# The transposed chunk of x is kept in one of three buffers from the convolution to the gate, two chunks on

## The chip, the cores and the metric

One core of one Trainium2 chip runs the kernel. The metric is device microseconds of one execution, as the median of several runs. A profiled execution gives the rows below; its times are microseconds (us) unless marked ns. PE is TensorE's matrix products, PEld its weight loads, DVE is VectorE, ACT ScalarE, POOL GpSimd and SP SyncE, which issues every DMA of this kernel; SPq is its queue.

## The reference

`x` has 4 sequences of 1024 tokens with 512 numbers each, all float32. What is computed, cut to the core:

```
xr, gate = split(x @ W_in.T)                     # 512 -> 2 x 1024
xr = xr + t_emb                                  # one row per sequence
xc = silu(causal_conv(xr, 4 taps) + b_conv)
xn = layernorm(xc) * ln_g + ln_b
Bm, Cm, dt = split(xn @ W_xproj.T)               # 3 x 16
dt = tanh(dt @ W_dt.T + b_dt) * 0.01
Ad = 1 - dt * tanh(A_log);  Bd = Bm * min(norm(xn), 1)
for each token:                                  # h: 16 states x 1024 channels
    h = clip(h * Ad + outer(Bd, xn), -10, 10);  y = Cm @ h
out = x + ((y + D * xn) * silu(gate)) @ W_out.T
```

## The kernel before

**Chunks.** The 1024 steps are worked through in 32 chunks (`NCH`) of 32 steps (`T`); a chunk holds 128 tokens, 32 steps of 4 sequences. Each engine has a program of its own, written out by hand, and they meet through semaphores; no planner orders anything.

**The scan.** VectorE runs the recurrence: for each step one instruction makes `w` from the state `g`, the decay `par` and the input term in the bank `xb` (L1119), and a second one clips `w` into the next `g` (L1124). The input terms come from TensorE: `bring_pair` (L400) writes pair p, the terms of steps 2p and 2p + 1, into two of four banks, and waits until the steps that read these banks before are done (`x_used`). Between the scan's instructions VectorE also does small pieces of the statistics of a later chunk (`between`).

**The front of a later chunk.** While chunk k is scanned, the chunks ahead are prepared. `x_in` is loaded four chunks ahead of use; at step 3 of chunk k TensorE transposes it into the bank `a_bank` (`x_transpose(k, A_XT)`, L391), ScalarE copies it out as `x_t` (`x_out`, L776), and TensorE multiplies `x_t` with the first half of `W_in` (`in_quad`, steps 5 to 8 and 14 to 17): that is the input of the convolution of chunk k + 3. For the gate of chunk k + 1 the same rows of x are loaded a second time into `x_gin` (two chunks later, at the end of SP's part of a chunk, L350), transposed again at step 6 (`x_transpose(k, A_XG)`), copied out as `x_g` (`x_gate_out`, L783) and multiplied with the second half of `W_in` at steps 23 to 31 (`GATE0_AT`, `GATE1_AT`).

**Places in the bank.** `a_bank` and `b_bank` are used in a fixed order; `job_a` and `job_b` number the uses, eight of `a_bank` per chunk, and these numbers are what the semaphores `a_full` and `a_free` are waited for.

**ScalarE** goes through its list in `one` (L889): y rows, tokens of the chunk (`tokens_out`), statistics (`raw_copy`), `x_out`, `deviation`, y out of the transposes, `x_gate_out`, `normed` (the activation `x_tok`, L797, which waits for VectorE's `shift`, L999), then the taps of the convolution, and so on. GpSimd takes over from `normed` (L252), does the convolution's additions and the gating.

**SP** issues per chunk 16 loads `xs` and 16 loads `uw` within the core, the load of `x_res`, the store of a result, the load of `x_in` and the load of `x_gin`, in this order.

**The loop.** `chunks` (L200) writes chunks -3 to 2 and the last ones straight, and turns twelve times over a body of two chunks, since most buffers alternate between two. It is used for TensorE, ScalarE, GpSimd and SP. VectorE's program is written out straight for all 32 chunks (L1128). The start, chunks -3 to -1, has functions of its own (`chunk_zero`, `chunk_one`, `chunk_two`).

Of the kernel before, what the change touches and what calls it, by code (L numbers as in the profile page):

```python
# [13 lines left out]
T = 32  # L14
# [32 lines left out]
A_TOK1, A_XT, A_XG, A_BK0, A_SEL, A_BK1, A_GATE0, A_UT = range(8)  # L47
# [3 lines left out]
def job_a(k, place):  # L51

    if isinstance(k, int):
        if k == -3:
            return 0
        if k == -2:
            return 4 if place == A_UT else 1 + (A_XT, A_TOK1).index(place)
        if k == -1:
            return 3 if place == A_SEL else 5 + (A_TOK1, A_XT, A_XG, A_BK0, A_BK1, A_GATE0, A_UT).index(place)
        if k == NCH - 3:  # L60
            return 8 * k + 12 + (A_TOK1, A_XG, A_BK0, A_SEL, A_BK1, A_GATE0, A_UT).index(place)
        if k == NCH - 2:
            return 8 * k + 11 + (A_XG, A_BK0, A_SEL, A_BK1, A_GATE0).index(place)
    return k * 8 + (12 + place)
# [18 lines left out]
def build(nc, x, vec, w_in, w_out, w_bc, w_dtx, w_dt, nvec, sel, ident, perm, mask, out):  # L83
    with ExitStack() as ctx:
# [6 lines left out]
        def sem(name):  # L91
# [25 lines left out]
        x_gin = sb("x_gin", [P, DM])  # L117
        x_t = sb("x_t", [P, KC, TOK])
        x_g = sb("x_g", [P, KC, TOK])
# [55 lines left out]
        x_loaded, xg_loaded, res_loaded, uw_loaded, stored = (  # L175
            sem(n) for n in ("x_loaded", "xg_loaded", "res_loaded", "uw_loaded", "stored"))
        xs_loaded = [sem(f"xs_{n}_loaded") for n in ("hi", "mid", "lo")]
        a_full, a_free, b_full, b_free, o_full = (sem(n) for n in ("a_full", "a_free", "b_full", "b_free", "o_full"))
        xt_ready, xg_ready, silu_done = (sem(n) for n in ("xt_ready", "xg_ready", "silu_done"))
# [20 lines left out]
        def chunks(eng, one):  # L200

            first = 3
            for k in range(-3, first):
                one(k, k % 2)
            turns = (NCH - 4 - first) // 2
            with eng.Fori(0, turns) as i:
                one(i * 2 + first, first % 2)
                one(i * 2 + (first + 1), (first + 1) % 2)
            for k in range(first + 2 * turns, NCH + 1):
                one(k, k % 2)  # L210

# [61 lines left out]
        def _(sp):  # L273
# [34 lines left out]
            def one(k, kp):  # L308
                np_ = (kp + 1) % 2
                front1, front2a, front2b = has(k, -3, NCH - 4), has(k, -2, NCH - 3), has(k, -1, NCH - 2)  # L310
# [9 lines left out]
                turned_g = val(job_a(k, A_XG) + 1) if front2b else None  # L320
                at_back, at_prev, at_gate, at_next = val((k - 2) * T), val((k - 1) * T), val((k + 2) * T), val((k + 4) * T)
                if front2b:
                    if has(k, 0, NCH):
                        sp.wait_ge(x_bc, pairs)
                    if at(k, -1):
                        sp.wait_ge(uw_zero, 2)
                    for ready, part in ((hi_ready, 0), (mid_ready, 1), (lo_ready, 2)):
                        for h in range(2):
                            sp.wait_ge(ready, by_h[h])
                            x_rows(np_, h, part)  # L330
                    sp.wait_ge(u_out, k2)
                    u_blocks(np_)
                if has(k, 1, NCH):
                    if has(k, 2, NCH):
                        sp.wait_ge(out_ready, k1)
                    sp.dma_start(x_res[:, :], x[:, bass.ds(at_prev, T), :]).then_inc(res_loaded, DMA)
                if has(k, 2, NCH):
                    if has(k, 3, NCH):
                        sp.wait_ge(stored, stored_before)
                    sp.dma_start(out[:, bass.ds(at_back, T), :], o_sb[kp][:, :]).then_inc(stored, DMA)  # L340
                if has(k, -3, NCH - 5):
                    sp.wait_ge(a_full, turned)
                    sp.dma_start(x_in[:, :], x[:, bass.ds(at_next, T), :]).then_inc(x_loaded, DMA)
                if at(k, -3):
                    for dst, src in ((w_in_s[:, :, DI:2 * DI], w_in_rows[:, :, DI:2 * DI]), (w_out_s[:, :, :], w_out)):
                        sp.dma_start(dst, src).then_inc(late_loaded, DMA)
                if front2a:
                    if front2b:
                        sp.wait_ge(a_full, turned_g)
                    sp.dma_start(x_gin[:, :], x[:, bass.ds(at_gate, T), :]).then_inc(xg_loaded, DMA)  # L350
# [9 lines left out]
        def _(pe):  # L360
# [20 lines left out]
            def x_transpose(k, place):  # L381

                open_a(k, place)
                if at(k, -3):
                    pe.wait_ge(vecs_loaded, VECS * DMA)
                if place == A_XT:
                    pe.wait_ge(x_loaded, (k + 4) * DMA)
                else:
                    pe.wait_ge(xg_loaded, (k + 2) * DMA)
                for c in range(KC):  # L390
                    mm = pe.transpose(a_bank[:, TOK * c:TOK * c + TOK], (x_in if place == A_XT else x_gin)[:, P * c:P * c + P],  # L391
                                      ident_s[:, :])
                mm.then_inc(a_full, 1)
# [100 lines left out]
            def project_in(bank, full, quad):  # L494

                for s in range(4):
                    in_quad(bank, full, x_t, quad, 0, s)
# [21 lines left out]
            def chunk_zero():  # L519

                x_transpose(-3, A_XT)
# [3 lines left out]
                project_in(b_bank, b_full, 0)  # L525
# [5 lines left out]
                project_in(y_ps, early_full[1], 1)  # L531
                x_transpose(-2, A_XT)
                weight_sums()

            def chunk_one():
# [6 lines left out]
                project_in(xb[0], early_full[0], 0)  # L542
                project_in(xb[1], early_full[1], 1)
# [3 lines left out]
            def chunk_two():  # L547
# [4 lines left out]
                x_transpose(-1, A_XT)  # L552
                x_transpose(-1, A_XG)
                open_b(-1, B_XR0)
                pe.wait_ge(xt_ready, 3)
                project_in(b_bank, b_full, 0)
                to_channels(-1, 0, 0)
                pe.wait_ge(early_free[1], 1)
                project_in(y_ps, early_full[1], 1)
# [3 lines left out]
                pe.wait_ge(xg_ready, 1)  # L563
                for s in range(4):
                    in_quad(a_bank, a_full, x_g, 0, DI, s)
# [7 lines left out]
                for s in range(4):  # L573
                    in_quad(b_bank, b_full, x_g, 1, DI, s)
                turn_u(-1)

            def one(k, kp):
# [9 lines left out]
                np_ = (kp + 1) % 2  # L587
                scan, back = has(k, 0, NCH - 1), has(k, 1, NCH)
                front1, front2a, front2b = has(k, 0, NCH - 4), has(k, 0, NCH - 3), has(k, 0, NCH - 2)
                for t in range(T):  # L590
# [18 lines left out]
                    if t == 3 and front1:  # L609
                        x_transpose(k, A_XT)  # L610
                    if t == 4 and back:
                        y_turn(k - 1, 1)
                    if t == 6 and front2b:
                        x_transpose(k, A_XG)
                    if t in XR0_AT and front1:
# [4 lines left out]
                        in_quad(b_bank, b_full, x_t, 0, 0, s)  # L620
# [4 lines left out]
                    if t in XR1_AT and front1:  # L625
# [3 lines left out]
                        in_quad(b_bank, b_full, x_t, 1, 0, s)  # L629
# [4 lines left out]
                    if t in GATE0_AT and front2b:  # L634
                        s = GATE0_AT.index(t)
                        if s == 0:
                            open_a(k, A_GATE0)
                            pe.wait_ge(xg_ready, k + 2)
                        in_quad(a_bank, a_full, x_g, 0, DI, s)
                    if t == 27 and scan:  # L640
                        y_turn(k, 0)
                    for s in range(4):
                        if GATE1_AT[s] == t and front2b:
                            if s == 0:
                                open_b(k, B_GATE1)
                            in_quad(b_bank, b_full, x_g, 1, DI, s)
# [3 lines left out]
            chunks(pe, one)  # L650
# [3 lines left out]
        def _(act):  # L654
# [177 lines left out]
            def chunk_zero():  # L832

                x_out(-3)
# [8 lines left out]
                x_out(-2)  # L843
# [23 lines left out]
            def chunk_two():  # L867
# [4 lines left out]
                x_out(k)  # L872
                deviation(k)
                x_gate_out(k)
# [14 lines left out]
            def one(k, kp):  # L889
# [17 lines left out]
                if front1:  # L907
                    x_out(k)
# [4 lines left out]
                if front2b:  # L913
                    x_gate_out(k)
# [34 lines left out]
            chunks(act, one)  # L949
# [305 lines left out]
```

## Time and profile before

| | |
|---|---|
| runs of the kernel | 1508.59, 1508.63, 1512.89 us; median 1508.63 |
| the profiled execution | 1509.88 us, its span 1508.1 us |
| TensorE's mean granted clock | 0.975 of full speed |
| packets of DMA | 159,936, 110.46 MB |

The span reaches from the first to the last instruction; what lies around it is the difference to the execution's own time. A row of the timeline gives start, duration, engine, line, operation and, in brackets, how long the engine was idle before it and what ended that. A row of a group gives count, total busy time, mean ns of one, and after the bar the idle time just before them with its releasers.

### The profile page before, as it was taken

To read this page: it belongs to the slowest core of one execution; us is meant where nothing else is said; L and a number is where in the kernel's file an instruction comes from. 1 tells how busy PE (TensorE), PEld (TensorE's weight loads), DVE (VectorE), ACT (ScalarE), POOL (GpSimd) and SP (SyncE) were. 2 spreads that over 40 slices of the span, in tenths; PEclk is the share of its full clock that TensorE was granted. 3 is DMA by queue.
4 is the path that set the end of the run, shared out by engine and by line. 5 is a ranking of instruction groups with operands and counts; after the bars stand their busy time and mean duration, and the time that the engine had idled before them with its cause. 6 is when DMAs were issued, how large, how long until landed. Compare 5 with 4: busy or idle time off the path is not lost.

```text
span 1508.1 us, 31050 instructions
## 1 busy us (share of the span) xinstructions
PE 1427.5 (95%) x9824; PEld 874.9 (58%) x9824; DVE 1385.9 (92%) x2540; ACT 974.1 (65%) x2439; POOL 897.8 (60%) x777
## 2 busy tenths in 40 slices
PE   6589999999999999999999999999999999998884
PEld 6565655566566555666655566665655656654331
DVE  4599999999999999999999999999999999999993
ACT  4776676776667677666677766667677666764100
POOL 2145666667666766766676676666666766674112
PEclk8899999999999999999999999999999999999986
DMA  6333233333332333333322333333333333322300
GB/s 212 69 62 72 65 70 71 77 72 74 82 77 67 69 72 81 66 81 81 68 68 67 84 72 73 83 69 69 68 79 73 72 83 75 69 64 67 74 13 21
DMA packets 159936, 110.46 MB, mean 73 GB/s; under 512 B 74864, under 2 KB 142704, under 8 KB 159744
## 3 DMA queue, kind: packets, MB, share of 16 engines
q1 hardware_dynamic: 159872, 109.73, 32.5%
q8 instruction: 25, 0.41, 0.1%
q14 instruction: 39, 0.32, 0.1%
HBM read 32.10 MB, written 8.39 MB: 27 GB/s over the span
## 4 chain that ended last, share of the span: by engine, by line
DVE 79%; PE 9%; issue 9%; ACT 1%; POOL 1%; DMA 0%; POOLq 0%; SPq 0%; DVEq 0%; ACTq 0%
DVE w L1119 42%; DVE g L1124 32%; PE b_bank L375 2%; PE xb L400 1%; PE y_ps L415 1%; PE o_ps L438 1%; PE a_bank L375 1%; DVE u L1019 1%; PE o_ps L452 1%; ACT taps L716 1%; DVE var L989 0%; PE o_ps L514 0%; DVE bcd_part L1005 0%; DMA vec_s<-vec_d 0%; DVE var L993 0%
## 5 line engine op out<-in xcount | busy, mean ns | idle before, releaser
L1119 DVE SCALAR_TENSOR_TENSOR w<-g,par,xb 128x512 f32<-128x512 f32 x1024 | 765.0, 747 | 37.2 <-PE xb L400 1.4
L1124 DVE TENSOR_SCALAR g<-w 128x512 f32<-128x512 f32 x1024 | 541.8, 529 | 25.8
L415 PE MATMUL y_ps<-g,cw 128*32 128x512 f32 x2048 | 277.1, 613 | 8.3 <-DVE g L1124 6.4
L438 PE MATMUL o_ps<-w_out_s,yg 128*128 128x512 f32 x512 | 273.0, 628 | 3.4 <-POOL yg L1157 3.4
L716 ACT ACTIVATE taps<-b_bank,vec_s 128x128 f32<-128x128 f32 x960 | 254.2, 413 | 25.0 <-PE b_bank L375 24.9
L375 PEld LDWEIGHTS b_bank<-x_t,w_in_s 128*128 128x128 f32 x1920 | 230.6, 192 | 47.1 <-issue 44.9
L375 PE MATMUL b_bank<-x_t,w_in_s 128*128 128x128 f32 x1920 | 252.3, 280 | 0.7 <-ACT taps L716 0.7
L400 PE MATMUL xb<-xs,uw 64*128 64x512 bf16 x1024 | 225.8, 438 | 24.3 <-DVE w L1119 23.7
L234 POOL TENSOR_TENSOR cv<-taps 128x512 f32<-128x512 f32 x61 | 73.2, 1199 | 273.6 <-ACT xc L709 214.4
L1149 POOL TENSOR_TENSOR y_sum<-y_sum,d_xn 128x512 f32<-128x512 f32 x64 | 92.1, 1439 | 170.1 <-ACT y_sum L686 170.1
L400 PEld LDWEIGHTS xb<-xs,uw 64*128 64x128 bf16 x1024 | 73.5, 140 | 186.1 <-DVE w L1119 95.9
L237 POOL TENSOR_TENSOR cv<-cv,taps 128x512 f32<-128x512 f32 x122 | 155.0, 1271 | 9.6
L375 PEld LDWEIGHTS a_bank<-x_g,w_in_s 128*128 128x128 f32 x1024 | 126.3, 195 | 50.2 <-issue 49.5
L375 PE MATMUL a_bank<-x_g,w_in_s 128*128 128x128 f32 x1024 | 138.5, 285 | 2.3 <-issue 1.9
L375 PEld LDWEIGHTS b_bank<-x_g,w_in_s 128*128 128x128 f32 x1024 | 119.0, 191 | 33.2 <-issue 33.2
L438 PEld LDWEIGHTS o_ps<-w_out_s,yg 128*128 128x128 f32 x512 | 81.6, 193 | 92.0 <-issue 88.2
L375 PE MATMUL b_bank<-x_g,w_in_s 128*128 128x128 f32 x1024 | 131.0, 281 | 0.0
L252 POOL TENSOR_TENSOR x_tok<-x_tok,g_row 128x512 f32<-128x512 f32 x60 | 88.2, 1470 | 54.2 <-ACT x_tok L797 54.2
L709 ACT ACTIVATE xc<-cv 128x512 f32<-128x512 f32 x61 | 69.1, 1133 | 70.7 <-POOLq L245 70.4
L797 ACT ACTIVATE x_tok<-x_tok,shift,rstd 128x512 f32<-128x512 f32 x64 | 48.7, 807 | 71.6 <-DVE shift L999 71.4
L1157 POOL TENSOR_TENSOR yg<-y_sum,gate 128x512 f32<-128x512 f32 x64 | 84.4, 1319 | 12.2 <-POOL y_sum L1149 8.4
L254 POOL TENSOR_TENSOR x_tok<-x_tok,b_row 128x512 f32<-128x512 f32 x60 | 80.4, 1339 | 4.7
(117 smaller groups left out, 1687.0 us busy)
## 6 DMA issues: line engine op xcount, KB each, us to landing
xs<-parts SPq DMA_DIRECT2D x512, 128.0 KB
x_in<-x_d SPq DMA_DIRECT2D x32, 256.0 KB
x_gin<-x_d SPq DMA_DIRECT2D x32, 256.0 KB
uw<-u_turned SPq DMA_DIRECT2D x512, 4.0 KB
x_res<-x_d SPq DMA_DIRECT2D x32, 256.0 KB
out_d<-o_sb SPq DMA_DIRECT2D x32, 256.0 KB
w_in_s<-w_in_d SPq DMA_DIRECT2D x4, 512.0 KB, 7.8
w_in_s<-w_in_d SPq DMA_DIRECT2D x1, 2048.0 KB, 15.6
```

What stands on the lines that cost most here:

```text
L237: eng.tensor_tensor(rows, rows, tp[:, :, tap, :, tap:tap + T], ALU.add).then_inc(step, 1)
L252: eng.tensor_tensor(x_tok[kp][h][:, :], x_tok[kp][h][:, :], g_row[:, h, :], ALU.mult).then_inc(ln_step, 1)
L254: eng.tensor_tensor(x_tok[kp][h][:, :], x_tok[kp][h][:, :], b_row[:, h, :], ALU.add).then_inc(x_ready, 1)
L375: mm = pe.matmul(bank[:, TOK * s:TOK * s + TOK], w_in_s[:, c, col0 + chan(jh):col0 + chan(jh) + P], src[:, c, :], start=(c == 0), stop=(c ...
L400: mm = pe.matmul(xb[(2 * p + r) % XB][:, :], uw[kp][64 * r:64 * r + 64, :, p], xs[kp][64 * r:64 * r + 64, p, :], start=True, stop=True)
L415: mm = pe.matmul(y_ps[32 * c:32 * c + 32, :], cw[grp][:, 32 * s:32 * s + 32], g[:, t % RING, :], start=(r == 0), stop=(r == 3), tile_posit ...
L438: mm = pe.matmul(o_ps[:, :], yg[:, B * jh:B * jh + B, :], w_out_s[:, jh, :], start=(jh == 0), stop=(jh == NT - 1))
L716: last = act.activation(taps[quad][:, d, tap, :, HIST:HIST + T], bank[:, TOK * d:TOK * d + TOK].rearrange("p (b t) -> p b t", b=B), ACT.Co ...
L1119: dve.scalar_tensor_tensor(out=w[:, :], in0=g[:, (t - 1) % RING, :], scalar=par[kp][:, 0, t:t + 1], in1=xb[t % XB][:, :], op0=ALU.mult, op ...
L1124: dve.tensor_scalar(g[:, t % RING, :], w[:, :], LIM, -LIM, ALU.min, ALU.max).then_inc(clipped, 1)
L1149: pool.tensor_tensor(y_sum[:, :, :], y_sum[:, :, :], d_xn[kp][:, :, :].rearrange("p a (b t) -> p (a b) t", t=T)[:, :, sl], ALU.add).then_i ...
L1157: pool.tensor_tensor(yg[:, :, sl], y_sum[:, :, :], gate[kp][:, :, :].rearrange("p a (b t) -> p (a b) t", t=T)[:, :, sl], ALU.mult).then_in ...
```

## The change

The second load of x for the gate, its transposes and its copy are taken out. `x_t` becomes three buffers. The copy of chunk k goes to buffer k mod 3, and the gate's products, which run two chunks after the copy of the same rows, read buffer (k + 1) mod 3. `a_bank` has seven uses per chunk instead of eight. Since a chunk's buffers now depend on k mod 2 and on k mod 3, TensorE and ScalarE go through the chunks with a new `chunks_by_six`: chunks -3 to 2 straight, a body of six chunks turned over four times, the last six chunks straight. GpSimd and SP keep the loop of two. The weights, the products and everything behind them are the same. The diff without the declarations, the numbers of `job_a` and the same edits in the start's functions:

```diff
@@ -44,7 +44,7 @@
 V_BCONV, V_G, V_B, V_D, V_TEMB, V_ALL = TAPS, TAPS + 1, TAPS + 2, TAPS + 3, TAPS + 4, TAPS + 4 + B
-A_TOK1, A_XT, A_XG, A_BK0, A_SEL, A_BK1, A_GATE0, A_UT = range(8)
+A_TOK1, A_XT, A_BK0, A_SEL, A_BK1, A_GATE0, A_UT = range(7)
 B_TOK0, B_XR0, B_XR1, B_GATE1 = range(4)
...
@@ -114,9 +114,8 @@
         x_in = sb("x_in", [P, DM])
-        x_gin = sb("x_gin", [P, DM])
-        x_t = sb("x_t", [P, KC, TOK])
-        x_g = sb("x_g", [P, KC, TOK])
+
+        x_t = [sb(f"x_t{i}", [P, KC, TOK]) for i in range(3)]
         taps = [sb(f"taps{q}", [P, 4, TAPS, B, HIST + T]) for q in range(2)]
         cv = sb("cv", [P, 512])
         xc = sb("xc", [P, NT, TOK])
...
@@ -208,6 +206,18 @@
                 one(i * 2 + (first + 1), (first + 1) % 2)
             for k in range(first + 2 * turns, NCH + 1):
                 one(k, k % 2)
+
+        def chunks_by_six(eng, one):
+
+            first = 3
+            for k in range(-3, first):
+                one(k, k % 2, k % 3)
+            turns = (NCH - 4 - first) // 6
+            with eng.Fori(0, turns) as i:
+                for n in range(first, first + 6):
+                    one(i * 6 + n, n % 2, n % 3)
+            for k in range(first + 6 * turns, NCH + 1):
+                one(k, k % 2, k % 3)
         def at(k, which):
...
@@ -344,10 +353,6 @@
                 if at(k, -3):
                     for dst, src in ((w_in_s[:, :, DI:2 * DI], w_in_rows[:, :, DI:2 * DI]), (w_out_s[:, :, :], w_out)):
                         sp.dma_start(dst, src).then_inc(late_loaded, DMA)
-                if front2a:
-                    if front2b:
-                        sp.wait_ge(a_full, turned_g)
-                    sp.dma_start(x_gin[:, :], x[:, bass.ds(at_gate, T), :]).then_inc(xg_loaded, DMA)
             chunks(sp, one)
             sp.wait_ge(stored, DMA * (NCH - 1))
...
@@ -378,18 +383,14 @@
                 if s == 3:
                     mm.then_inc(full, 1)
-            def x_transpose(k, place):
-
-                open_a(k, place)
+            def x_transpose(k):
+
+                open_a(k, A_XT)
                 if at(k, -3):
                     pe.wait_ge(vecs_loaded, VECS * DMA)
-                if place == A_XT:
-                    pe.wait_ge(x_loaded, (k + 4) * DMA)
-                else:
-                    pe.wait_ge(xg_loaded, (k + 2) * DMA)
+                pe.wait_ge(x_loaded, (k + 4) * DMA)
                 for c in range(KC):
-                    mm = pe.transpose(a_bank[:, TOK * c:TOK * c + TOK], (x_in if place == A_XT else x_gin)[:, P * c:P * c + P],
-                                      ident_s[:, :])
+                    mm = pe.transpose(a_bank[:, TOK * c:TOK * c + TOK], x_in[:, P * c:P * c + P], ident_s[:, :])
                 mm.then_inc(a_full, 1)
             def bring_pair(k, kp, p):
...
@@ -584,7 +583,7 @@
                 if at(k, -1):
                     chunk_two()
                     return
-                np_ = (kp + 1) % 2
+                np_, n3 = (kp + 1) % 2, (k3 + 1) % 3
                 scan, back = has(k, 0, NCH - 1), has(k, 1, NCH)
                 front1, front2a, front2b = has(k, 0, NCH - 4), has(k, 0, NCH - 3), has(k, 0, NCH - 2)
                 for t in range(T):
...
@@ -607,17 +606,15 @@
                     if t == 2 and front2a:
                         raw_stats(k)
                     if t == 3 and front1:
-                        x_transpose(k, A_XT)
+                        x_transpose(k)
                     if t == 4 and back:
                         y_turn(k - 1, 1)
-                    if t == 6 and front2b:
-                        x_transpose(k, A_XG)
                     if t in XR0_AT and front1:
                         s = XR0_AT.index(t)
                         if s == 0:
                             open_b(k, B_XR0)
                             pe.wait_ge(xt_ready, k + 4)
-                        in_quad(b_bank, b_full, x_t, 0, 0, s)
+                        in_quad(b_bank, b_full, x_t[k3], 0, 0, s)
                     if t == 11 and front2b:
                         to_channels(k, np_, 0)
                     if t == 16 and front2b:
...
@@ -635,19 +632,18 @@
                         s = GATE0_AT.index(t)
                         if s == 0:
                             open_a(k, A_GATE0)
-                            pe.wait_ge(xg_ready, k + 2)
-                        in_quad(a_bank, a_full, x_g, 0, DI, s)
+                        in_quad(a_bank, a_full, x_t[n3], 0, DI, s)
                     if t == 27 and scan:
                         y_turn(k, 0)
                     for s in range(4):
                         if GATE1_AT[s] == t and front2b:
                             if s == 0:
                                 open_b(k, B_GATE1)
-                            in_quad(b_bank, b_full, x_g, 1, DI, s)
+                            in_quad(b_bank, b_full, x_t[n3], 1, DI, s)
                     if t == 31 and front2a:
                         turn_u(k)
-            chunks(pe, one)
+            chunks_by_six(pe, one)
         @block.scalar
...
@@ -770,18 +766,11 @@
                 act.wait_ge(raw_full, k + 3)
                 act.activation(raw[:, :], o_ps[:, 0:KIND + 1], ACT.Copy).then_inc(raw_out, 1)
-            def x_out(k):
+            def x_out(k, k3):
                 act.wait_ge(a_full, job_a(k, A_XT) + 1)
-                act.activation(x_t[:, :, :].rearrange("p a b -> p (a b)"), a_bank[:, :], ACT.Copy).then_inc(xt_ready, 1)
+                act.activation(x_t[k3][:, :, :].rearrange("p a b -> p (a b)"), a_bank[:, :], ACT.Copy).then_inc(xt_ready, 1)
                 act.wait_ge(xt_ready, k + 4)
-                act.sem_inc(a_free, 1)
-
-            def x_gate_out(k):
-
-                act.wait_ge(a_full, job_a(k, A_XG) + 1)
-                act.activation(x_g[:, :, :].rearrange("p a b -> p (a b)"), a_bank[:, :], ACT.Copy).then_inc(xg_ready, 1)
-                act.wait_ge(xg_ready, k + 2)
                 act.sem_inc(a_free, 1)
             def deviation(k):
...
@@ -869,9 +858,8 @@
                 k, kp = -1, 1
                 tokens_out(k, kp)
                 raw_copy(k)
-                x_out(k)
+                x_out(k, 2)
                 deviation(k)
-                x_gate_out(k)
                 normed(k, kp)
                 high(k, kp, 0)
                 taps_of(k, 0)
...
@@ -905,13 +893,11 @@
                     tokens_out(k, kp)
                     raw_copy(k)
                 if front1:
-                    x_out(k)
+                    x_out(k, k3)
                 if front2a:
                     deviation(k)
                 if back:
                     turned_out(k - 1, 1)
-                if front2b:
-                    x_gate_out(k)
                 if front2a:
                     normed(k, kp)
                 if front1:
...
@@ -946,7 +932,7 @@
                 if front2b:
                     gates(k, 1, np_)
-            chunks(act, one)
+            chunks_by_six(act, one)
         @block.vector
```

## Rows read from the trace of the kernel before

**Rows 1.** The page: span, engines, scan instruction | idle before, releaser.

```profile
span 1508.1 us, 31050 instructions
...
PE 1427.5 (95%) x9824; PEld 874.9 (58%) x9824; DVE 1385.9 (92%) x2540; ACT 974.1 (65%) x2439; POOL 897.8 (60%) x777
...
L1119 DVE SCALAR_TENSOR_TENSOR w<-g,par,xb 128x512 f32<-128x512 f32 x1024 | 765.0, 747 | 37.2 <-PE xb L400 1.4
```

**Rows 2.** Groups by line on VectorE, 200 to 1400 us.

```profile
L1119 DVE SCALAR_TENSOR_TENSOR w<-g,par,xb 128x512 f32<-128x512 f32 x880 | 657.4, 747 | 30.8
L1124 DVE TENSOR_SCALAR g<-w 128x512 f32<-128x512 f32 x880 | 466.4, 530 | 21.7
```

**Rows 3.** Busy time by stretch: length, then PE, PEld, DVE, ACT, POOL.

```profile
395.90:439.60 43.70, 43.70 (x309) 26.82 (x307) 41.76 (x77) 30.67 (x78) 29.12 (x26) 1.00 0.34 74
```

**Rows 4.** Timeline of TensorE, one chunk of the loop.

```profile
393.81 0.22 PE L491 MATMUL a_bank<-ident_b,u_parts 128*128 128x128 bf16 x1
...
393.96 0.44 PE L400 MATMUL xb<-xs,uw 64*128 64x512 bf16 x2
...
402.46 0.66 PE L391 MATMUL a_bank<-ident_s,x_gin 128*128 128x128 f32 x4
...
410.02 0.15 PEld L400 LDWEIGHTS xb<-xs,uw 64*128 64x128 bf16 x2 [0.76 <-DVE w L1119]
```

**Rows 5.** Timeline of VectorE, the same chunk.

```profile
396.57 0.75 DVE L1119 SCALAR_TENSOR_TENSOR w<-g,par,xb 128x512 f32<-128x512 f32 x1
...
406.01 0.15 DVE L999 TENSOR_TENSOR shift<-raw,rstd 128x1 f32<-128x1 f32 x1
```

**Rows 6.** Timeline of ScalarE, the same chunk.

```profile
395.54 0.60 ACT L677 ACTIVATE y_row<-y_ps 128x512 f32<-128x512 f32 x1 [0.19 <-PE y_ps L415]
...
403.15 0.60 ACT L783 ACTIVATE x_g<-a_bank 128x512 f32<-128x512 f32 x1 [0.30 <-PE a_bank L391]
...
406.19 1.52 ACT L797 ACTIVATE x_tok<-x_tok,shift,rstd 128x512 f32<-128x512 f32 x2 [2.44 <-DVE shift L999]
```

**Rows 7.** Timeline of SP's queue, the same chunk.

```profile
391.23 10.73 SPq L295 DMA_DIRECT2D xs<-parts  x16
...
420.10 0.66 SPq L350 DMA_DIRECT2D x_gin<-x_d  x1
...
434.85 5.24 SPq L295 DMA_DIRECT2D xs<-parts  x8
```

**Rows 8.** Timeline of TensorE at the start.

```profile
79.82 6.24 PE L375 MATMUL a_bank<-x_g,w_in_s 128*128 128x128 f32 x32 [1.87 <-issue]
...
90.18 0.44 PE L400 MATMUL xb<-xs,uw 64*128 64x512 bf16 x2
```

**Rows 9.** Timeline of ScalarE at the start.

```profile
67.77 0.58 ACT L783 ACTIVATE x_g<-a_bank 128x512 f32<-128x512 f32 x1
...
68.53 1.52 ACT L797 ACTIVATE x_tok<-x_tok,shift,rstd 128x512 f32<-128x512 f32 x2 [0.18 <-ACT x_g L783]
...
78.60 1.12 ACT L736 ACTIVATE d_xn<-a_bank,vec_s 128x128 f32<-128x128 f32 x4
```

**Rows 10.** Timeline of VectorE at the start.

```profile
68.09 0.16 DVE L999 TENSOR_TENSOR shift<-raw,rstd 128x1 f32<-128x1 f32 x1
...
90.73 0.75 DVE L1119 SCALAR_TENSOR_TENSOR w<-g,par,xb 128x512 f32<-128x512 f32 x1 [1.35 <-PE xb L400]
```

**Rows 11.** DMA: span; 90 to 177; 300 to 1265 us; landings at start.

```profile
q8 instruction: 25, 0.41, 0.1%
...
q8 instruction: 5, 0.08, 0.4%
...
q14 instruction: 17, 0.14, 0.1%
...
ident_s<-ident_d SPq DMA_DIRECT2D x1, 64.0 KB, 2.9
...
vec_s<-vec_d SPq DMA_DIRECT2D x1, 48.0 KB, 5.8
```

More of the change, by code:

```diff
@@ L58, in job_a @@
         if k == -1:
-            return 3 if place == A_SEL else 5 + (A_TOK1, A_XT, A_XG, A_BK0, A_BK1, A_GATE0, A_UT).index(place)
+            return 3 if place == A_SEL else 5 + (A_TOK1, A_XT, A_BK0, A_BK1, A_GATE0, A_UT).index(place)
         if k == NCH - 3:
-            return 8 * k + 12 + (A_TOK1, A_XG, A_BK0, A_SEL, A_BK1, A_GATE0, A_UT).index(place)
+            return 7 * k + 11 + (A_TOK1, A_BK0, A_SEL, A_BK1, A_GATE0, A_UT).index(place)
         if k == NCH - 2:
-            return 8 * k + 11 + (A_XG, A_BK0, A_SEL, A_BK1, A_GATE0).index(place)
-    return k * 8 + (12 + place)
+            return 7 * k + 10 + (A_BK0, A_SEL, A_BK1, A_GATE0).index(place)
+    return k * 7 + (11 + place)
 def job_b(k, place):
@@ L174, in build @@
         early_full, early_free = ([sem(f"{n}{q}") for q in range(2)] for n in ("early_full", "early_free"))
-        x_loaded, xg_loaded, res_loaded, uw_loaded, stored = (
-            sem(n) for n in ("x_loaded", "xg_loaded", "res_loaded", "uw_loaded", "stored"))
+        x_loaded, res_loaded, uw_loaded, stored = (sem(n) for n in ("x_loaded", "res_loaded", "uw_loaded", "stored"))
         xs_loaded = [sem(f"xs_{n}_loaded") for n in ("hi", "mid", "lo")]
         a_full, a_free, b_full, b_free, o_full = (sem(n) for n in ("a_full", "a_free", "b_full", "b_free", "o_full"))
-        xt_ready, xg_ready, silu_done = (sem(n) for n in ("xt_ready", "xg_ready", "silu_done"))
+        xt_ready, silu_done = (sem(n) for n in ("xt_ready", "silu_done"))
         taps_free, conv_step, conv_done = ([sem(f"{n}{q}") for q in range(2)] for n in ("taps_free", "conv_step", "conv_done"))
@@ L309, in one @@
                 np_ = (kp + 1) % 2
-                front1, front2a, front2b = has(k, -3, NCH - 4), has(k, -2, NCH - 3), has(k, -1, NCH - 2)
+                front1, front2b = has(k, -3, NCH - 4), has(k, -1, NCH - 2)
                 def val(v):
@@ L319, in one @@
                 turned = val(job_a(k, A_XT) + 1) if front1 else None
-                turned_g = val(job_a(k, A_XG) + 1) if front2b else None
-                at_back, at_prev, at_gate, at_next = val((k - 2) * T), val((k - 1) * T), val((k + 2) * T), val((k + 4) * T)
+                at_back, at_prev, at_next = val((k - 2) * T), val((k - 1) * T), val((k + 4) * T)
                 if front2b:
@@ L492, in turn_u, with project_in @@
                           start=True, stop=True).then_inc(a_full, 1)
-            def project_in(bank, full, quad):
+            def project_in(bank, full, src, quad):
                 for s in range(4):
-                    in_quad(bank, full, x_t, quad, 0, s)
+                    in_quad(bank, full, src, quad, 0, s)
             def channel_rows():
@@ L519, in chunk_zero @@
             def chunk_zero():
-                x_transpose(-3, A_XT)
+                x_transpose(-3)
                 channel_rows()
@@ L524, in chunk_zero @@
                 pe.wait_ge(first_loaded, FIRST * DMA)
-                project_in(b_bank, b_full, 0)
+                project_in(b_bank, b_full, x_t[0], 0)
                 pe.wait_ge(proj_loaded, PROJ * DMA)
@@ L530, in chunk_zero @@
                 pe.wait_ge(second_loaded, SECOND * DMA)
-                project_in(y_ps, early_full[1], 1)
-                x_transpose(-2, A_XT)
+                project_in(y_ps, early_full[1], x_t[0], 1)
+                x_transpose(-2)
                 weight_sums()
@@ L541, in chunk_one @@
                 pe.wait_ge(rows_ready, 4)
-                project_in(xb[0], early_full[0], 0)
-                project_in(xb[1], early_full[1], 1)
+                project_in(xb[0], early_full[0], x_t[1], 0)
+                project_in(xb[1], early_full[1], x_t[1], 1)
                 select(-1, 0)
@@ L551, in chunk_two @@
                 raw_stats(-1)
-                x_transpose(-1, A_XT)
-                x_transpose(-1, A_XG)
+                x_transpose(-1)
                 open_b(-1, B_XR0)
                 pe.wait_ge(xt_ready, 3)
-                project_in(b_bank, b_full, 0)
+                project_in(b_bank, b_full, x_t[2], 0)
                 to_channels(-1, 0, 0)
                 pe.wait_ge(early_free[1], 1)
-                project_in(y_ps, early_full[1], 1)
+                project_in(y_ps, early_full[1], x_t[2], 1)
                 to_channels(-1, 0, 1)
@@ L562, in chunk_two @@
                 open_a(-1, A_GATE0)
-                pe.wait_ge(xg_ready, 1)
                 for s in range(4):
-                    in_quad(a_bank, a_full, x_g, 0, DI, s)
+                    in_quad(a_bank, a_full, x_t[0], 0, DI, s)
                 pe.wait_ge(early_free[0], 1)
@@ L573, in chunk_two, with one @@
                 for s in range(4):
-                    in_quad(b_bank, b_full, x_g, 1, DI, s)
+                    in_quad(b_bank, b_full, x_t[0], 1, DI, s)
                 turn_u(-1)
-            def one(k, kp):
+            def one(k, kp, k3):
                 if at(k, -3):
@@ L628, in one @@
                             open_b(k, B_XR1)
-                        in_quad(b_bank, b_full, x_t, 1, 0, s)
+                        in_quad(b_bank, b_full, x_t[k3], 1, 0, s)
                     if t == 18 and front2b:
@@ L637, in one @@
                             open_a(k, A_GATE0)
-                            pe.wait_ge(xg_ready, k + 2)
-                        in_quad(a_bank, a_full, x_g, 0, DI, s)
+                        in_quad(a_bank, a_full, x_t[n3], 0, DI, s)
                     if t == 27 and scan:
@@ L832, in chunk_zero @@
             def chunk_zero():
-                x_out(-3)
+                x_out(-3, 0)
                 channel_rows()
@@ L842, in chunk_zero @@
                 tap_products(-3, 1, y_ps, early_free[1], 0, 2)
-                x_out(-2)
+                x_out(-2, 1)
                 tap_products(-3, 1, y_ps, early_free[1], 2, 4)
@@ L887, in chunk_two, with one @@
                 gates(k, 1, 0)
-            def one(k, kp):
+            def one(k, kp, k3):
                 if at(k, -3):
```

1 line of the change is left out of this document (removed).

## The prediction

> **What bounds the kernel now.** I read the page of the profile first for the shares: TensorE is counted busy 95% of the span and VectorE 92% [rows 1], so the page alone doesn't say which of the two sets the time. The groups by line settle it. Between 200 and 1400 us the two instructions of the scan, 880 of each, show idle time of 30.8 and 21.7 us before them, 35 and 25 ns apiece, and neither row names a releaser: VectorE waits there for no other engine, and the gaps are its own hand-over from `w` to `g` and back [rows 2]. Over the whole span just 1.4 us of its scan waits are put down to TensorE [rows 1]. The table by stretches says the same: in a chunk of 43.70 us VectorE is busy 41.76, and 64 gaps of 30 ns account for the rest [rows 3]. So the scan sets the pace from about 90 us on, and TensorE, ScalarE and the queue keep up, however busy they look.
>
> How closely TensorE keeps up is read from the timeline of one chunk. Pair 1 of the chunk that begins at 393.8 us comes at 393.96 and takes 0.44, so it is there at 394.40 [rows 4]; the third scan step, the first that needs it, begins at 396.57 [rows 5]. With 0.11 us from a pair's end to the step that it releases (90.18 plus 0.44 to 90.73, the one place where that wait decides [rows 8, 10]), TensorE's lead at a chunk's start is 396.57 - 394.40 - 0.11 = 2.06 us. Later in the chunk, at 410.02, TensorE itself waits 0.76 us for VectorE [rows 4]. Its 95% is therefore no bound, but its lead is only about 2 us.
>
> **The second transposes and their copy, in the loop.** Four transposes go, 0.66 us at 402.46 [rows 4]: 32 times 0.66 is 21 us of TensorE. What follows them starts earlier until the first wait for VectorE at 410.02, which then grows from 0.76 to about 1.3 us. Gain on the scan: 0. The copy `x_g` of 0.60 us goes from ScalarE, 19 us in all; behind it ScalarE idles 2.44 us until VectorE's `shift` (the copy ends at 403.75, the next activation begins at 406.19) [rows 6]. The next activation moves by 0. GpSimd and all of ScalarE behind it hang on that activation, so their phase against VectorE, and with it what they disturb there, stays too.
>
> **The second load.** One 256 KB load per chunk goes from SP's queue, issued at 420.10 in 0.66 us as the last thing of SP's chunk; the queue then rests until 434.85 [rows 7]. Its wait for the second transposes goes as well, and the next `xs` load waits for the scan, not for this. Gain 0; without that rest it would be worth the 0.66 us of issue per chunk.
>
> **A longer life of `x_t`.** No wait is added. The copy that overwrites a buffer waits for transposes which stand behind the gate products of that buffer in TensorE's own order. The products that read `x_t[n3]` read memory written two chunks earlier. Cost 0.
>
> **The start.** Here a piece of the change does lie on the path. The third scan step waits 1.35 us for pair 1 [rows 10]. Pair 1 (90.18) stands behind the 64 gate products of the start, the first of which begins at 79.82 [rows 8]; it waits for the copies `d_xn` on ScalarE, 78.60 plus 1.12 [rows 9]. Going back through ScalarE one comes to `x_tok` at 68.53, which began when the copy `x_g` (67.77 plus 0.58) had ended, while `shift` was ready at 68.09 plus 0.16 = 68.25 [rows 9, 10]. Without `x_g` it begins about 0.03 us behind `shift` (406.01 plus 0.15 against 406.19 in the loop [rows 5, 6]), at 68.28: 68.53 - 68.28 = 0.25 us earlier. I take -0.25 us. Bounds: 0, if something else in that chain is due at the same moment; -1.35, the whole wait, if those products, whose first 32 take 6.24 us [rows 8], came out faster. Nothing in the edit gives TensorE more work ahead of them, so I stay near 0.
>
> **The loop of six.** The three buffers need the chunk's number modulo 3 and its parity, so TensorE and ScalarE now turn over six chunks, four times, instead of two chunks, twelve times. TensorE's waits and instructions per chunk are otherwise as before. What differs is code. The queue q8 brought 5 packets of instructions, 0.08 MB, in the two straight chunks from 90 to 177 us [rows 11]; I take q8 for TensorE's, whose 309 products and 307 weight loads are most of a chunk's instructions [rows 3]. Between 300 and 1265 us q8 brought nothing: the answer lists q14 alone [rows 11]. So a loop of two chunks, five packets of 16 KB, is fetched once and held. At the chunk that begins at 393.8 us, a new turn, the product before the jump starts at 393.81 and pair 1 at 393.96, with no idle time [rows 4]: a jump to held code costs nothing that can be seen. Six chunks are 15 packets, 240 KB. The trace shows nothing of that size held, and no jump to code that isn't held. The cost is 0 below, if it is held. Otherwise each of the three jumps back waits for one load. The nearest rows: a 64 KB load of the start lands 2.9 us after issue, a 48 KB one behind others after 5.8 [rows 11]. I take 2.9, since an instruction packet is smaller than either and has a queue of its own, and keep 5.8 for the upper bound, since `xs` loads are being issued at that moment (10.73 us of them from 391.23 [rows 7]). What hides it is TensorE's lead of 2.06: the scan loses 2.9 - 2.06 = 0.84 us at a jump, three times 2.5 us; at 5.8 it is 3.74, three times 11.2. ScalarE's own jump falls together with this: its first copy of the chunk, 395.54, waits for TensorE anyway [rows 6], so I add nothing for it. Its waits for TensorE also hide it. What is late next is pair 2 and the statistics; they move with the scan's own delay and cost no second time.
>
> The Trainium skill, "Runtime: NRT & Kernel Launch", section "Instruction fetch mechanics", speaks against the change here: it says a taken branch whose target lies outside a window of two pages has to wait for a DMA of that page, and it gives TensorE's instruction memory as 128 KiB in pages of 16 KiB. By the first statement the present loop, five pages long, would stall at each of its turns, and this trace shows no gap at 393.96; by the second the present body fits and one of six chunks doesn't, with which the trace agrees as far as it goes. By that memory size the sum below is unchanged; if such a branch cost nothing, it would be 2.5 us less.
>
> **Sum.** 1509.88 (span 1508.1 and 1.8 around it) - 0.25 + 2.5 = 1512.1 us for an execution like the profiled one. That one lay 1.25 us above the median of the runs, 1508.63; on the median: 1510.9, so 1511.
>
> **Rivals.** First, *the code is held, or the fetch ends within the lead*: 1508.63 - 0.25 = 1508.4. For it: every jump in the trace is free. Against it: straight code was fetched continually at this size.
> Second, *the fetch is slow*, on the other side, slower: at 5.8 us 1508.63 - 0.25 + 11.2 = 1519.6. Measurement can tell about 0.3%, 4.5 us, from no change; this point is passed when a fetch takes more than 2.06 + (4.5 + 0.25) / 3 = 3.6 us, only 0.7 above my value. For it: the `xs` burst at the same moment. Against it: the 2.9 us row.
> Third, *TensorE is the bound after all*: 31 chunks times 0.66 us less, 1508.6 - 20.5 = 1488. For it: busy 95%. Against it: no scan step of the loop names TensorE as releaser, and TensorE waits for VectorE in the chunk.
>
> **How the numbers follow.** Fetch not held and below 3.6 us: 0.50, my forecast. Held or hidden: 0.17. Slow fetch: 0.28. TensorE or something near it on the path: 0.05. Slower by over 0.3% is that third chance, 0.28; faster the last, 0.05; the rest 0.67. The range goes from 1507, below the held case, whose own start may give a little over 1 us, to 1518, which takes in fetches up to 5.3 us; beyond it I leave some 0.1 above and 0.07 below.
>
> **What the profile after would show.** Scan rows of 747 and 530 ns with no idle put down to others, except three places near 481, 743 and 1005 us (chunks 9, 15, 21), where the third step waits 0.5 to 1.5 us for pair 1. q8 with some 80 packets (the present 25 [rows 11], 10 for four more bodies, three turns of 15) if the code isn't held, about 35 if it is. TensorE's waits for VectorE up by 0.5 us a chunk, ScalarE's wait for `shift` at 3 us. The third scan step's wait at the start shorter by 0.25. I'd be wrong if a wait shows in every chunk, if the jumps cost more than 1.5 us each, or if VectorE's own instructions change their duration.

## The result, and the profile after

The changed kernel takes 1518.76 us (median of 4, 1517.9 to 1521.18), the kernel before, beside it, 1509.2 us: ratio 1.0058, 95% interval 1.004 to 1.0076. It is slower, and by more than the 4.5 us that I had set as the bound. The forecast named "no change" as likeliest; what happened is the rival on the slower side, a jump back that isn't hidden, though not where I had put it.

The page of the profiled execution (1521.18 us) first; in a group's row the last part is the idle time before it.

```profile
span 1519.4 us, 30439 instructions
...
PE 1424.2 (94%) x9696; PEld 865.8 (57%) x9696; DVE 1388.6 (91%) x2540; ACT 954.8 (63%) x2407; POOL 896.5 (59%) x777
...
q8 instruction: 86, 1.41, 0.4%
q14 instruction: 64, 0.52, 0.1%
...
L1105 DVE SCALAR_TENSOR_TENSOR w<-g,par,xb 128x512 f32<-128x512 f32 x1024 | 765.1, 747 | 37.8 <-PE xb L401 2.1
...
L786 ACT ACTIVATE x_tok<-x_tok,shift,rstd 128x512 f32<-128x512 f32 x64 | 48.6, 807 | 99.1 <-DVE shift L985 99.1
```

ScalarE's busy time fell by 19 us and TensorE has 128 products fewer, as forecast, and a scan instruction still takes 747 ns [rows 1]. Instruction packets on q8 went from 25 to 86 [rows 11]. The span grew by 11.3 us. To see where, take from VectorE's timeline the start of each chunk's first scan instruction (every 32nd of the 1024, counted from chunk 0); the differences are the chunks' lengths in us:

```
chunk                     8      9      10     14     15     16     20     21     22
before                    43.74  43.64  43.72  43.75  43.63  43.75  43.75  43.65  43.76
after                     43.76  46.60  43.77  43.79  46.68  43.76  43.76  47.07  44.24
after, both straight      43.67  43.60  43.67  43.66  43.57  43.69  43.71  43.59  43.69
after, ScalarE straight   43.67  44.98  43.67  43.70  44.96  43.70  43.69  45.35  44.09
after, TensorE straight   43.78  47.88  44.31  43.78  47.40  44.33  43.77  47.34  44.21
before, ScalarE by six    43.77  47.31  43.54  43.48  48.67  43.52  43.47  48.30  43.54
```

The first two lines answer it (the others belong to the experiments). Chunk 1 begins 0.42 us later than before, at 132.59 against 132.17. Chunks 9, 15 and 21, those behind the three jumps, are longer by 2.96, 3.05 and 3.42 us, 9.4 in all; chunk 22 adds 0.5 and chunk 29, near the end, 0.9. The other chunks behind chunk 0 stand within 0.3 us of before, those inside the loop mostly within 0.05. The 0.9 of chunk 29 isn't of the jumps: with both programs straight this chunk takes 44.53 us too.

What happens at such a jump is seen on ScalarE's timeline:

```profile
482.32 0.60 ACT L699 ACTIVATE gate<-b_bank 128x512 f32<-128x512 f32 x1 [0.24 <-ACT u_turned L807]
488.00 0.60 ACT L673 ACTIVATE y_row<-y_ps 128x512 f32<-128x512 f32 x1 [5.08 <-issue]
...
490.67 0.25 ACT L767 ACTIVATE raw<-o_ps 128x81 f32<-128x81 f32 x1
```

on TensorE's:

```profile
481.47 0.22 PE L492 MATMUL a_bank<-ident_b,u_parts 128*128 128x128 bf16 x1
483.61 0.44 PE L401 MATMUL xb<-xs,uw 64*128 64x512 bf16 x2 [1.92 <-DVE w L1105]
```

and on VectorE's, where what is bracketed is the scan's loss:

```profile
487.70 0.75 DVE L1105 SCALAR_TENSOR_TENSOR w<-g,par,xb 128x512 f32<-128x512 f32 x1 [0.67 <-PE xb L401]
...
490.96 0.28 DVE L975 TENSOR_SCALAR var<-raw,square 128x1 f32<-128x1 f32 x1 [1.27 <-ACT raw L767]
...
493.71 1.51 DVE L1110 TENSOR_SCALAR g<-w 128x512 f32<-128x512 f32 x1
```

`gate` is the last instruction of ScalarE's body, `y_row` the first of the next turn. Between them lie 5.08 us in which ScalarE waits for nothing that the profile shows; at the other two jumps it is 5.16 and 5.21. In the kernel before, `y_row` came 0.19 us behind [rows 6]. The packets of the queue q14 fit a wait for code: one begins at 485.61, takes 0.70 us and ends 1.7 us ahead of `y_row`, and in the kernel before q14 brings none from 482.9 to 501 us. The statistics `raw` come so late that VectorE, which does a piece of them between two scan steps, stands still for 1.27 us, and for 1.98 and 2.02 at the other two jumps; this is the largest loss at each of them.

TensorE's gap is 1.92 us (the releaser named in its row is not the one: that step had ended). Pair 1 is then there at 484.05, just before the third scan step at 484.22, so this pair held up nothing. The 0.67 us are pair 2, whose products begin at 486.94. TensorE's table by stretches (length, PE, PEld, DVE, ACT, POOL, granted clock, DMA) shows half clock, 1.2 GHz, ahead of it:

```profile
482.00:484.00 2.00, 0.39 (x5) 0.17 (x6) 1.90 (x4) 0.68 (x2) 1.90 (x2) 1.00 0.55 110
484.00:486.00 2.00, 2.00 (x15) 1.10 (x14) 1.90 (x4) 0.00 (x0) 1.78 (x2) 0.71 0.62 117
486.00:488.00 2.00, 2.00 (x9) 1.23 (x8) 1.30 (x3) 0.00 (x1) 0.05 (x1) 0.50 0.55 118
```

The eight transposes there, four and four, take 1.12 and 1.06 us; with the clock full, in the second experiment, they take 0.66 and 0.60. So the 0.67 us may well be TensorE's jump too, by way of the clock, though pair 1 was in time. It doesn't go so each time: in chunk 15 TensorE pauses for 1.94 us and once more for 1.44, the clock stays full and no pair is late. In chunk 21 the clock falls behind the second pause, of 1.61 us, and then a pair is late by 1.09. What decides that isn't shown. The third loss, at 493.71, is a clip of 1.51 us where [rows 2] give a mean of 530 ns; it falls together with GpSimd's first instruction after a pause (493.67).

### The profile page after: what moved, and what is told of

Its sections match the earlier page's. It is cut to its first block, busy times and chain, and to the rows that moved or that the text cites. A ratio compares the mean times of both kernels' runs of the same rounds, so it can differ in the third digit from the quotient of the medians.

```text
span 1519.4 us, 30439 instructions
## 1 busy us (share of the span) xinstructions
PE 1424.2 (94%) x9696; PEld 865.8 (57%) x9696; DVE 1388.6 (91%) x2540; ACT 954.8 (63%) x2407; POOL 896.5 (59%) x777
## 4 chain that ended last, share of the span: by engine, by line
DVE 76%; PE 12%; issue 9%; ACT 2%; POOL 1%; DMA 0%; ACTq 0%; POOLq 0%; SPq 0%; DVEq 0%
DVE w L1105 40%; DVE g L1110 31%; PE b_bank L380 3%; PE xb L401 2%; PE y_ps L416 1%; PE a_bank L380 1%; PE o_ps L439 1%; DVE u L1005 1%; PE o_ps L453 1%; ACT taps L712 1%; DVE var L975 0%; PE o_ps L515 0%; DMA vec_s<-vec_d 0%; DVE bcd_part L991 0%; DVE var L979 0%
## 5 line engine op out<-in xcount | busy, mean ns | idle before, releaser
L380 PEld LDWEIGHTS b_bank<-x_t,w_in_s 128*128 128x128 f32 x2944 | 351.6, 193 | 87.7 <-issue 85.8
L380 PE MATMUL b_bank<-x_t,w_in_s 128*128 128x128 f32 x2944 | 388.6, 282 | 1.1 <-ACT x_t L772 0.8
L380 PEld LDWEIGHTS a_bank<-x_t,w_in_s 128*128 128x128 f32 x1024 | 125.5, 194 | 50.2 <-issue 49.5
L380 PE MATMUL a_bank<-x_t,w_in_s 128*128 128x128 f32 x1024 | 137.7, 284 | 2.4 <-ACT d_xn L732 2.4
L786 ACT ACTIVATE x_tok<-x_tok,shift,rstd 128x512 f32<-128x512 f32 x64 | 48.6, 807 | 99.1 <-DVE shift L985 99.1
L416 PEld LDWEIGHTS y_ps<-g,cw 128*32 128x32 f32 x2048 | 41.0, 108 | 77.5 <-issue 43.8
L732 ACT ACTIVATE d_xn<-a_bank,vec_s 128x128 f32<-128x128 f32 x256 | 76.1, 426 | 8.9 <-PE a_bank L485 8.9
```

The costliest lines, as they stand in the source:

```text
L380: mm = pe.matmul(bank[:, TOK * s:TOK * s + TOK], w_in_s[:, c, col0 + chan(jh):col0 + chan(jh) + P], src[:, c, :], start=(c == 0), stop=(c ...
L416: mm = pe.matmul(y_ps[32 * c:32 * c + 32, :], cw[grp][:, 32 * s:32 * s + 32], g[:, t % RING, :], start=(r == 0), stop=(r == 3), tile_posit ...
```

## The experiments

In the expectations "the kernel before" is the original one, measured on the same chip: 1510.17 us beside the first four, 1510.94 beside the others.

**Both programs straight.** Edit, the same for TensorE and ScalarE:

```diff
+        def chunks_straight(eng, one):
+            for k in range(-3, NCH + 1):
+                one(k, k % 2, k % 3)
...
-            chunks_by_six(pe, one)
+            chunks_straight(pe, one)
...
-            chunks_by_six(act, one)
+            chunks_straight(act, one)
```

> The changed kernel, with TensorE's and ScalarE's programs written out straight, no loop on either. If the 9 to 11 us lie in the three jumps back: 1508 to 1510 us, ratio to the kernel before 0.999 to 1.001, all chunks at 43.4 to 43.8 us. If the change's own work costs (buffers, phase of GpSimd against VectorE): still about 1518.

1508.01 us, ratio 0.9986 (0.9976 to 0.9996). With all of the changed work in place and no jump, the loss is gone and a little more. So the changed work costs nothing; the loops do.

**Only ScalarE straight.** The edit above for `act` alone.

> The changed kernel with only ScalarE's program straight; TensorE still turns over six chunks and jumps back three times. If ScalarE's jump is the loss (idle 5.1 us behind it, the statistics late) and TensorE's 1.9 us lie within its lead: 1508 to 1510.5, no waits of VectorE near 481, 743 and 1005 us. If TensorE's jump is the loss, as my prediction had it: still 1515 to 1519.

1514.16 us, ratio 1.0034 (1.0021 to 1.0048): about half of the loss is left, which neither theory had. The three chunks are 1.4 to 1.8 us longer than straight ones, yet VectorE waits for nobody in the first two of them. TensorE's gap is there, and pair 1 is still in time for the third step (481.13 against 481.24):

```profile
480.69 0.44 PE L406 MATMUL xb<-xs,uw 64*128 64x512 bf16 x2 [1.88 <-DVE w L1110]
```

Compared instruction by instruction with the same chunk of the straight kernel, VectorE loses in two places: `shift`, one number per partition, takes 1.23 us instead of 0.15, and one clip 1.30 instead of 0.70. VectorE's row, then GpSimd's, then the same two instructions in the straight kernel:

```profile
490.49 1.23 DVE L990 TENSOR_TENSOR shift<-raw,rstd 128x1 f32<-128x1 f32 x1
```

```profile
490.37 1.34 POOL L1148 TENSOR_TENSOR yg<-y_sum,gate 128x512 f32<-128x512 f32 x1
```

```profile
491.97 0.15 DVE L990 TENSOR_TENSOR shift<-raw,rstd 128x1 f32<-128x1 f32 x1
```

```profile
490.40 1.35 POOL L1148 TENSOR_TENSOR yg<-y_sum,gate 128x512 f32<-128x512 f32 x1
```

A GpSimd instruction had begun 0.12 us ahead of `shift`, and `shift` ended when that one did (491.72 against 491.71). In the straight kernel `shift` began 0.22 us after that instruction of GpSimd had ended, and lost nothing. Chunk 15 shows the same two losses. So TensorE's jump leaves pair 1 in time, and still costs: ScalarE and GpSimd, which hang on TensorE, fall on other places of the scan. That this is the cause is read from these coincidences; no run moved GpSimd alone. In chunk 21 three waits come before `shift`, 0.57 and 0.28 us for pairs and 0.59 for `raw`, behind a stretch in which the granted clock was 0.60 and 0.55. The Trainium skill, "SBUF — State Buffer", section "SBUF: two separate sides", says that VectorE and GpSimd share a pair of ports, and that the instruction which starts first holds it to its end, where a VectorE instruction with two inputs in SBUF meets one of GpSimd that reads SBUF, among other cases. The end of `shift` in these rows agrees.

**Only TensorE straight.** The edit for `pe` alone.

> The changed kernel with only TensorE's program straight; ScalarE still turns over six chunks. If ScalarE's jump is the loss: 1515 to 1519, with chunks 9, 15 and 21 some 2.5 to 3 us longer. If TensorE's jump is the loss: 1508 to 1510.5.

1522.63 us, ratio 1.0083 (1.0069 to 1.0097), above the 1515 to 1519 expected. ScalarE's jump alone costs the whole loss. In the profiled executions its three chunks lose more (4.2, 3.8 and 3.7 us) than with both jumps; the two ratios don't settle that, as their intervals overlap. TensorE's timeline and the table by stretches show where it goes:

```profile
482.29 2.01 PE L458 MATMUL o_ps<-w_all,xc 128*128 128x81 f32 x16
487.68 1.11 PE L398 MATMUL a_bank<-ident_s,x_in 128*128 128x128 f32 x4 [3.38 <-ACTq L763]
...
489.31 1.94 PE L421 MATMUL y_ps<-g,cw 128*32 128x512 f32 x8
```

```profile
484.00:486.00 2.00, 0.30 (x3) 0.15 (x2) 1.90 (x4) 0.00 (x0) 0.00 (x0) 1.00 0.55 123
486.00:488.00 2.00, 0.32 (x2) 0.32 (x3) 0.95 (x2) 1.99 (x5) 0.00 (x0) 0.63 0.56 114
488.00:490.00 2.00, 2.00 (x10) 0.74 (x12) 1.04 (x4) 1.89 (x7) 0.00 (x0) 0.50 0.56 120
490.00:492.00 2.00, 2.00 (x12) 0.83 (x5) 1.93 (x5) 1.11 (x2) 0.00 (x0) 0.50 0.56 117
492.00:494.00 2.00, 2.00 (x12) 1.71 (x10) 0.14 (x1) 0.60 (x1) 1.00 (x1) 0.66 0.54 173
```

and VectorE's timeline what comes of it:

```profile
488.96 0.27 DVE L980 TENSOR_SCALAR var<-raw,square 128x1 f32<-128x1 f32 x1 [1.98 <-ACT raw L772]
494.23 0.75 DVE L1110 SCALAR_TENSOR_TENSOR w<-g,par,xb 128x512 f32<-128x512 f32 x1 [2.09 <-PE xb L406]
```

TensorE isn't late itself here; it stands still for 3.38 us for the bank that ScalarE has yet to copy out. Late in the pause its clock falls to half, for 6.8 us in all by these rows, and eight products of the contraction that take 1.06 us in an undisturbed chunk take 1.94. Now pairs come late too: 1.98 us lost to the statistics and 2.09 to a pair. In the changed kernel, where TensorE jumps as well, it pauses for less at a time: 1.92 us in chunk 9, 1.94 and 1.44 in chunk 15, 1.81 and 1.61 in chunk 21.

**The kernel before, ScalarE alone by six.**

```diff
+        def chunks_by_n(eng, one):
+            first, n = 3, 6
...
+            with eng.Fori(0, turns) as i:
+                for m in range(first, first + n):
+                    one(i * n + m, m % 2)
...
-            chunks(act, one)
+            chunks_by_n(act, one)
```

> The kernel before, with its second load, transposes and copy, and ScalarE alone turning over six chunks. If ScalarE's jump is the loss, whatever the work: 1515 to 1519, three chunks 2.5 to 3 us longer. If the loss needs the changed work: 1508 to 1510.

1522.97 us, ratio 1.0083 (1.0069 to 1.0096), the three chunks 3.7 to 5.0 us longer, again more than expected: besides 1.9 to 3.3 us for the statistics each loses 1.1 to 1.2 to a pair. The loss needs nothing of the change but the length of ScalarE's loop.

**The jump announced.** The changed kernel, loops of six kept:

```diff
-            with eng.Fori(0, turns) as i:
+            with nc.Fori(0, turns, engines=bass.OrderedEngineSet([eng.engine]), hint_back_edge=True) as i:
```

```profile
481.61 0.60 ACT L673 ACTIVATE y_row<-y_ps 128x512 f32<-128x512 f32 x1 [0.28 <-PE y_ps L416]
```

```profile
479.88 0.22 PE L492 MATMUL a_bank<-ident_b,u_parts 128*128 128x128 bf16 x1
480.03 0.43 PE L401 MATMUL xb<-xs,uw 64*128 64x512 bf16 x2
```

q8 still brings 84 packets. The same jumps to the same code, fetched as often, cost nothing that can be measured when the code is asked for ahead. The loss is the wait for code.

**The kernel before, both straight.** The edit of the first experiment in the kernel before.

> The kernel before, with TensorE's and ScalarE's programs straight, nothing else changed. The changed kernel written so had chunks of 43.57 and 43.68 us, 0.07 shorter than the kernel before. If that comes from the straight code: the same here, 1507.5 to 1508.5, and within 0.1% of the changed kernel written straight. If it comes from the removed transposes and copies: 43.64 and 43.75, about 1510.

1508.57 us, ratio 0.9984 (0.9975 to 0.9992); chunks 9 and 10 take 43.58 and 43.68. Straight code makes both kernels 0.1 to 0.2% faster, and the removed load, transposes and copies have no measurable part in it: 0.9986 with them removed, 0.9984 with them in place. Why ScalarE's straight code shortens a chunk by 0.07 us wasn't tested; the mean clip is 528 ns here and 526 in the straight changed kernel against 529 before.

**The kernel before, ScalarE by four.** As with six, with `n = 4`.

> The kernel before, with ScalarE alone turning over four chunks, six times, so five jumps back. From the packets ScalarE has about 9 KB of code per chunk: four chunks are 36 KB, six 54 KB. If four are not held, each jump costs what it did with six, 4.2 us: 1529 to 1532. If four are held, no jump costs: 1509 to 1511.

1538.07 us, ratio 1.0176 (1.0161 to 1.0191). Four chunks aren't held either, and the waits of ScalarE list five jumps:

```profile
ACT y_row L689 <- issue: 25.7, 5, 5.4
```

The chunks behind them, 7, 11, 15, 19 and 23, take 47.46, 49.01, 49.45, 49.68 and 49.70 us: up to 6.0 more per jump, not 4.2. The later ones lose 3.0 to 3.2 us to the statistics and 1.8 to 2.4 to a pair, the first 2.18 and 1.08. The clock goes with that: over the ten us from 400 it is granted at 0.83 in mean, over the ten from 578, 759, 940 and 1121 at 0.66. Also `gate` ends 1.5 us behind the chunk's first scan step at the first jump and 2.7 at the others, so that the same gap delays `raw` by more.

**The addition of x on TensorE.**

```diff
+                    pe.wait_ge(res_loaded, (k + 1) * DMA)
+                    pe.matmul(o_ps[:, :], ident_s[:, :], x_res[:, :], start=False, stop=True).then_inc(o_full, 1)
...
-                if back:
-                    add_x(k - 1, np_)
```

> The changed kernel with both programs straight, and TensorE's freed time used: the addition of x to the output (GpSimd, 1.45 us per chunk) becomes one more product on TensorE, with the identity, into the bank of the output; x is loaded at the start of SP's chunk. A clip of VectorE takes 0.43 us when GpSimd rests and 0.5 to 0.7 when it works. If one GpSimd instruction less shows there: 0.15 to 0.3 us less per chunk, 1499 to 1504. If TensorE's 1.1 us more make pairs late: 1510 or more.

1512.32 us, ratio 1.0008 (0.9999 to 1.0016); the same kernel without this edit had 0.9986, so by the ratios it is some 3 us behind: a miss. No pair is late; a chunk takes 43.90. GpSimd works 1.45 us less, but reaches the next `y_sum` out of a pause at another place of the scan:

```profile
492.03 1.06 DVE L1116 TENSOR_SCALAR g<-w 128x512 f32<-128x512 f32 x1
```

That clip took 0.60 in the straight kernel. So here the place of GpSimd's instructions seems to count for more than their number.

## Why the prediction was right or wrong

**The loop's work: gain 0, no wait added.** Right. Straight against straight the change is worth nothing that can be measured (0.9986 and 0.9984). ScalarE's wait for `shift` took up what the copy left free: in total 99.1 us of idle time, against 71.4 in the kernel before.

**The start, -0.25.** The link held: `x_tok` now begins 0.04 us behind `shift` (69.69 against 69.49 plus 0.16). The gain can't be seen: in the ten profiled kernels chunk 1 began anywhere from 130.1 to 133.8 us, since the start as a whole moves by more. The third scan step's wait for pair 1 was 0.33 us here, not 1.35 less 0.25; but it takes 0.27 to 0.33 or 1.34 to 1.71 with either kernel, and goes with the clock that TensorE was granted just before: from 77 to 87 us it is 0.83 in mean here and in the other three with the short wait, 0.66 to 0.68 in the kernel before and the rest.

**How many jumps and packets.** Three jumps, as said, and 86 packets on q8 where about 80 were forecast for code that isn't held.

**TensorE's jump, 0.84 us each.** The load was about right and its start wrong. From the start of q8's packet (480.80) to pair 1 (483.61) 2.8 us pass, but the packet begins 0.9 us before TensorE's last product ends (481.69). So the gap is 1.8 to 1.9 us, not 2.9, and lies within the lead of 2.06. What it costs, 1.4 to 1.8 us a jump with ScalarE straight, comes in other ways: through GpSimd's place in the scan, which I had taken as fixed, and in chunk 21 also through the clock.

**ScalarE's jump, nothing added.** This is the step that failed. I wrote that its jump falls together with TensorE's and that its waits for TensorE also hide it. ScalarE's gap is 5.1 to 5.2 us, between two and three times TensorE's. It begins when `gate` has ended at 482.92 and ends at 488.00, and `y_row` could have gone when the contraction ended at 485.1, so 2.9 us were hidden by nothing. From the start of its packet on q14 (485.61) to `y_row` are 2.4 us, no more than TensorE's 2.8; the difference is that this packet begins 2.7 us after ScalarE's last instruction. Why so late isn't shown. I had priced the fetch once, for the engine that I was looking at, and never asked what ScalarE has to deliver in the first 5 us of a chunk and how early: `raw`, which VectorE takes at the sixth step.

**The price.** 2.5 us were forecast for the three jumps; the profiled execution lost 9.4 in their chunks. The rival of the slow fetch gave 1519.6 us and had the sign and about the size, but by a 5.8 us load on TensorE, which isn't what happened. The median of 1518.76 us lies above the range of 1507 to 1518; on the 1508.63 us that the forecast started from, the measured ratio gives 1517.4, just inside it. The range's upper end was worked out from TensorE's fetch alone, so that it reached this far is luck. Two of the prediction's own signs of being wrong came: the jumps cost more than 1.5 us each, and clips of VectorE changed their duration at them.

**What is held.** TensorE's loop of five packets is held, and that of fifteen isn't, as the trace before had let me expect. For ScalarE two chunks are held and four aren't. I estimate its code at 9 KB per chunk: with six chunks in its loop q14 brings 64 packets of 8 KB instead of 39, for 22 chunks more that are fetched.

## What to carry to other kernels

Before a loop is made longer, count for every engine that turns over it what its body has in code, and look in the trace whether instruction packets stop while it runs; if they would no longer stop, each turn can cost a wait on that engine, as here, and it must be set against what that engine owes in its first microseconds, not against the lead of the busiest one. An engine with 37% idle time can still be the one whose stall counts. If the longer period is needed, announce the jump or write the program straight: the change was then free, though it won nothing, since what it removed lay off the scan's path.

## What the runs showed of the hardware

Announcing the jump at the top of a turn took ScalarE's gap from 5.1 us to 0.28 and TensorE's from 1.9 to nothing. Late in a pause of 3.4 us in TensorE its granted clock fell to half for 6.8 us, in which a late engine's delay was paid a second time. VectorE instructions that met a GpSimd instruction just begun took 1.1 to 1.5 us instead of 0.15 to 0.7, and chunks in which VectorE waited for no engine became 1.4 us longer by two such meetings.
